# A fused two-block vision tower: feature-major tokenizer and FFNs, summed mixture of experts, products summed by TensorE

**Profile.** One profiled execution on the slowest core, in us unless ns is written; L12 is line 12 of the kernel. 1 busy time (PEld: TensorE's weight loads), 2 busy tenths in 40 slices (PEclk: granted clock), 3 DMA queues, 4 the chain that ended last, 5 costly groups with the idle time before them and its releaser, 6 DMA issues.

```text
span 150.8 us, 2130 instructions; the slowest of 8 cores (146.4 to 150.8 us)
## 1 busy us (share of the span) xinstructions
PE 133.8 (89%) x778; PEld 80.2 (53%) x778; DVE 72.4 (48%) x201; ACT 48.3 (32%) x126; POOL 32.8 (22%) x48
## 2 busy tenths in 40 slices
PE   5598897999899999896599897989999999999990
PEld 4254563536634665575378664434564565464350
DVE  0001653500574104498712667864467939945603
ACT  3001441352473341211220226245431832641320
POOL 8210200100100001246300490060014303501701
PEclk9999999999999999999956999999999999999998
DMA  4899999999999999999976000010001001000000
GB/s 114 157 289 337 323 348 328 341 342 341 337 289 294 347 335 356 341 299 349 339 168 147 26 0 0 14 49 0 0 0 52 11 2 49 10 0 4 0 0 20
DMA packets 7243, 25.47 MB, mean 169 GB/s; under 512 B 1317, under 2 KB 2425, under 8 KB 5881
## 3 DMA queue, kind: packets, MB, share of 16 engines
q1 hardware_dynamic: 6800, 25.11, 52.6%
q10 hardware_dynamic: 434, 0.24, 0.8%
HBM read 24.61 MB, written 0.07 MB: 164 GB/s over the span
## 4 chain that ended last, share of the span: by engine, by line
PE 59%; DVE 16%; issue 8%; DMA 6%; POOL 4%; SPq 3%; ACT 2%; POOLq 0%; DVEq 0%; ACTq 0%
PE f_bank L509 7%; PE a_bank L509 6%; PE a_bank L674 5%; PE f_bank L860 5%; DMA w<-in_weights 4%; PE f_bank L877 3%; PE a_bank L548 2%; SPq L426 2%; POOL rstd L438 2%; PE f_bank L526 2%; PE a_bank L630 2%; DMA w<-w 2%; PE a_bank L526 2%; PE s_bank L522 2%; PE s_bank L844 2%
## 5 line engine op out<-in xcount | busy, mean ns | idle before, releaser
L438 POOL TENSOR_TENSOR rstd<-var_eps,minus_half 72x1 f32<-72x1 f32 x14 | 8.1, 583 | 99.5 <-DVE var_eps L1220 93.9
L877 PE MATMUL f_bank<-w,hid 128*72 128x256 f32 x64 | 15.5, 382 | 0.0
L1218 DVE BATCH_NORM_STATS2 stats<-a_bank 72x6 f32<-72x256 f32 x4 | 1.7, 428 | 24.2 <-PE a_bank L674 8.4
L509 PE MATMUL a_bank<-w,xt 128*72 128x256 f32 (+1 forms) x40 | 12.8, 445 | 0.5 <-ACT xt L1026 0.5
L860 PE MATMUL f_bank<-w,x 128*72 128x512 f32 x24 | 11.0, 597 | 0.2 <-ACT x L1135 0.2
L509 PE MATMUL f_bank<-w,xt 128*72 128x512 f32 (+1 forms) x28 | 10.2, 505 | 0.9 <-DVE xt L1237 0.6
L877 PEld LDWEIGHTS f_bank<-w,hid 128*72 128x72 f32 x64 | 8.6, 143 | 3.8
L674 PE MATMUL a_bank<-w,scratch 128*72 128x256 f32 x36 | 8.3, 380 | 0.1
L509 PEld LDWEIGHTS a_bank<-w,xt 128*72 128x72 f32 x40 | 5.8, 153 | 4.4 <-issue 2.8
L548 PE MATMUL a_bank<-w,scratch 128*72 128x256 f32 x12 | 5.6, 640 | 2.6 <-DMA w<-in_weights 2.6
L993 ACT ACTIVATE z<-centred,rstd 72x128 f32<-72x128 f32 x5 | 2.0, 401 | 18.3 <-POOL rstd L438 18.3
(11 more groups left out here) (264 smaller groups left out, 260.3 us busy)
## 6 DMA issues: line engine op xcount, KB each, us to landing
w<-in_weights SPq DMA_DIRECT2D x10, 1024.0 KB, 25.2
w<-in_weights SPq DMA_DIRECT2D x6, 768.0 KB, 20.6
w<-in_weights SPq DMA_DIRECT2D x8, 512.0 KB, 16.8
w<-in_weights SPq DMA_DIRECT2D x12, 256.0 KB, 17.0
w<-in_residuals SPq DMA_DIRECT2D x1, 1440.0 KB
w<-w SPq DMA_DIRECT2D x18, 36.0 KB
kc<-in_constants SPq DMA_DIRECT2D x1, 279.0 KB, 7.6
scratch<-in_patches ACTq DMA_DIRECT2D x3, 72.0 KB, 6.1
```

The costliest lines, as they stand in the source:

```text
L438: nc.gpsimd.tensor_tensor(rstd[:, n:n + 1], var_eps[:, n:n + 1], minus_half[:], ALU.pow).then_inc(rstd_ready, 1)
L509: last = nc.tensor.matmul(o, lhs[:, k], weight(name, k, n, cols), start=start and k == 0, stop=stop and k == kn - 1)
L877: product = nc.tensor.matmul(o, hid[:, k], weight(f"e{e}_down", k, D, slice(0, D)), start=k == 0 and not last, stop=k == FB - 1)
```

**Old kernel.**

| what | before |
|---|---|
| time, median of 3 runs | 152.52 us (152.5 to 153.76) |
| the profiled execution's span, core 0, the slowest | 150.8 us |
| PE busy | 133.8 us (89%), 778 matmul instructions |
| DVE busy | 72.4 us (48%) |
| ACT busy | 48.3 us (32%) |
| POOL busy | 32.8 us (22%) |
| chain that ended last | PE 59%, DVE 16%, issue 8%, DMA 6%, POOL 4% |
| granted TensorE clock, 73 to 82 us | 0.62 (1.00 in every other stretch up to 93 us) |
| DMA, 7.6 to 73 us | 297 to 350 GB/s |

**Reference program.**

```python
h = silu(patches @ W1 + b1) @ W2 + b2                      # 768 -> 256 -> 256
n = layernorm(h)
x = n + linear_attention(ln(n, g1, be1))                   # elu+1 features, 16 heads of 16
h = h + x + gelu(ln(x, g2, be2) @ w1 + b1) @ w2 + b2       # 256 -> 1024 -> 256
n = layernorm(h)
gate = top4(softmax(n @ router.T))                         # 2 shared, 16 routed experts, 256 -> 128 -> 256
h = h + sum_s down_s(gelu(up_s(n))) + sum_r gate_r * down_r(gelu(up_r(n)))
# attention across the heads of each token, then a reshape that mixes tokens and heads
Q, K, V = (proj(W, b) for n_h_s_d)                         # [n, heads, tokens, 16]
scores = einsum('nqhd,nkhd->nhqk', Q, K) / 4
out = einsum('nhql,nlhd->nqhd', softmax(scores), V).reshape(n, s, e)
h = h + out @ Wo.T + bo
h = h + sum_e gate_e * encoder_layer_e(layernorm(h))       # four dense experts, top 2 gated per image
```

**Patch.** The tokenizer, the first FFN and the mixture hold 128 columns of weights in TensorE and stream the 72 tokens, so that hidden layers come out with features on the partitions and need no transpose; biases there are added by the activation. Each routed expert's down projection goes to a place of its own in PSUM, and VectorE multiplies it by its gate and adds it to the residual. W1 is used in its three parts with warm-up matmuls between; the patches come in one transfer, the biases by ScalarE's queue, and the constants in two pieces. In the attention across heads VectorE's products of five queries are summed over the 16 features or keys by TensorE with the identity; GpSimd keeps three. The reshape is one group of matmuls of masked outputs with a table of places (`mix_at`, a new weight), then one copy. The residual rows come replicated from memory and are loaded before the second expert's weights. The numbers of warm-up matmuls change. The diff, cut to its core:

```diff
-WARM = {"load": 4, "norm0": 1, "norm1": 4, "norm2": 6, "heads": 8, "rest": 5, "pieces": 1, "rows": 2, "back": 2,
+WARM = {"load": 11, "part0": 5, "part1": 3, "norm0": 1, "y": 4, "norm1": 9, "norm2": 9, "norm3": 6, "scores": 1, "heads": 5, "rest": 1, "back": 2,
         "norm4": 8}
...
-KEY_SHARE, VALUE_SHARE = 3, 2
-PART = HALF // PARTS
...
+SUMMED = 5
+GROUP = 4
+SPAN = 5
+HALVES = 2
+MIX_COLUMNS = 2 * HALVES * 2 * IMG * SPAN + HALVES * IMG * 2 * TOK
...
+def mix_places():
+
+    first = np.zeros((P, 2, HALVES, IMG, 2, SPAN), np.float32)
+    for p in range(P):
+        b, i, s = p // FIRST, p % FIRST // TOK, p % FIRST % TOK
+        for odd in range(2):
+            first[p, odd, (odd + s // GROUP) % HALVES, i, b, (s + GROUP * odd) // (2 * GROUP)] = 1
+    rest = np.zeros((P, HALVES, IMG, 2 * TOK), np.float32)
+    for p in range(P):
+        at = TOK * (p // REST) + FIRST - TOK + p % REST
+        rest[p, at // GROUP % HALVES, IMG - 1, at // (2 * GROUP)] = 1
+    return np.concatenate([first.reshape(P, -1), rest.reshape(P, -1)], axis=1)
...
+            sp.dma_start(kc[:, K_IDENT:K_BLOCK], constants[:, K_IDENT:K_BLOCK]).then_inc(ident_dma, 16)
+            for _ in range(2):
+                load(next(names))
+            sp.dma_start(kc[:, K_BLOCK:], constants[:, K_BLOCK:]).then_inc(shape_dma, 16)
             for dst, src in ((rt, router), (gt, gate), (be2_rows, be2)):
                 sp.dma_start(dst[:], src).then_inc(gates_dma, 16)
             for name in names:
+                if name == "e1_qkv":
+
+                    sp.wait_ge(sum_full, 3)
+                    sp.dma_start(res_rows.rearrange("p a b c -> p (a b c)"), residuals).then_inc(residual_dma, 16)
...
+                    sp.wait_ge(sum_full, 4)
                 load(name)
 
-            sp.wait_ge(sum_full, 4)
-            sp.dma_start(res_rows.rearrange("p a b c -> p (a b c)"),
-                         residuals.rearrange("a b c -> (a b c)").partition_broadcast(T)).then_inc(residual_dma, 16)
...
-            cube = [P, HALF - KEY_SHARE, HEADS, HD]
+            cube = [P, HALF - SUMMED, HEADS, HD]
             pool.wait_ge(q_copied, 1)
             pool.wait_ge(first_copied, 1)
-            nc.gpsimd.tensor_tensor(heads_prod[:, a], q_sb[:, a].unsqueeze(2).to_broadcast(cube),
+            nc.gpsimd.tensor_tensor(heads_prod[:, on_pool], q_sb[:, on_pool].unsqueeze(2).to_broadcast(cube),
                                     k_sb.unsqueeze(1).to_broadcast(cube), ALU.mult).then_inc(pool_products, 1)
             pool.wait_ge(first_copied, 2)
 
             pool.wait_ge(heads_exp, 1)
-            for a in (slice(VALUE_SHARE, PART), slice(PART, HALF)):
-                cube = [P, a.stop - a.start, HD, HEADS]
-                nc.gpsimd.tensor_tensor(heads_prod[:, a], hs[:, a].unsqueeze(2).to_broadcast(cube),
-                                        v_sb.unsqueeze(1).to_broadcast(cube), ALU.mult).then_inc(pool_products, 1)
+            nc.gpsimd.tensor_tensor(heads_prod[:, on_pool], hs[:, on_pool].unsqueeze(2).to_broadcast(cube),
+                                    v_sb.unsqueeze(1).to_broadcast(cube), ALU.mult).then_inc(pool_products, 1)
+            pool.wait_ge(residual_dma, 16)
+            nc.gpsimd.tensor_tensor(bias1, bias1, bias2, ALU.add).then_inc(bias1_ready, 1)
...
-            stay_warm(a_bank[1], "load")
-            for k in range(KP):
...
+            stay_warm(f_bank[0], "load")
+            tok_bank = [a_bank[1], a_bank[0]]
+            pe.wait_ge(patch_dma, 16)
+            for part in range(W1_PARTS):
+                wait_weight(f"tok_w1{part}")
+                for c in range(C):
+                    for k in range(KW * part, KW * (part + 1)):
+                        last = nc.tensor.matmul(tok_bank[c][:, 0:T], w[:, D * k + P * c:D * k + P * (c + 1)], xp[:, k],
+                                                start=k == 0, stop=k == KP - 1)
+                    if part == W1_PARTS - 1:
+                        last.then_inc(tok_full, 1)
+                if part < W1_PARTS - 1:
+                    stay_warm(f_bank[0], f"part{part}")
             pe.wait_ge(row_dma, 16)
             pe.wait_ge(first_row_set, 1)
             add_bias(total, "tok_b2")
-            pe.wait_ge(ident_dma, 16)
-            pe.wait_ge(tok_copied, 1)
-            transpose_tokens(a_bank[1], z).then_inc(tok_t_full, 1)
...
-            add_bias(up_bank[0][0:T, :], "l0_b1", slice(0, BANK))
+            stay_warm(f_bank[1], "y")
...
-            def ffn_up(b, k):
-                last = nc.tensor.matmul(up_bank[b][0:T, :], xt[:, k], weight("l0_up", k, FF, slice(BANK * b, BANK * (b + 1))),
...
+            def ffn_up(j):
+                if j >= len(ffn_bank):
+                    pe.wait_ge(hid_ready, j - len(ffn_bank) + 1)
+                for k in range(C):
+                    last = nc.tensor.matmul(ffn_bank[j % len(ffn_bank)][:, 0:T],
+                                            weight("l0_up", k, FF, slice(P * j, P * (j + 1))), xt[:, k],
+                                            start=k == 0, stop=k == C - 1)
+                last.then_inc(up_full, 1)
+
+            def ffn_down(j):
+                pe.wait_ge(hid_ready, j + 1)
+                return nc.tensor.matmul(total, hid[:, j], weight("l0_down", j, D, slice(0, D)),
+                                        start=False, stop=j == FB - 1)
+
+
+            lead = 3
+            for j in range(lead):
+                ffn_up(j)
             add_residual(total, h[:])
             wait_weight("l0_down")
-            ffn_down(0, 2)
-            ffn_transpose(1)
-            ffn_down(2, FB).then_inc(sum_full, 1)
+            for j in range(FB):
+                if j + lead < FB:
+                    ffn_up(j + lead)
+                last = ffn_down(j)
+            last.then_inc(sum_full, 1)
...
-            moe_bank = [f_bank[0], f_bank[1], f_bank[2], a_bank[4], a_bank[0]]
-            for g, (_, n) in enumerate(UP_GROUPS):
+
+            def moe_up(e):
+
+                g, j = divmod(e, PER_BANK)
+                _, n = UP_GROUPS[g]
                 wait_weight(f"moe_up{g}")
-                project(moe_bank[g][0:T, 0:n * P], xt, f"moe_up{g}", n * P, slice(0, n * P)).then_inc(moe_up_full, 1)
-            moe_t_bank = [a_bank[1], a_bank[3], f_bank[0], f_bank[1], f_bank[2]]
...
+                if e % 2 == 0 and e >= 6:
+                    pe.wait_ge(moe_gelu, e // 2 - 2)
+                for k in range(C):
+                    last = nc.tensor.matmul(f_bank[e // 2 % 3][:, T * (e % 2):T * (e % 2 + 1)],
+                                            weight(f"moe_up{g}", k, n * P, slice(P * j, P * (j + 1))), xt[:, k],
+                                            start=k == 0, stop=k == C - 1)
+                if e % 2:
+                    last.then_inc(moe_up_full, 1)
+
+            def moe_down(e):
+
+                g, j = divmod(e, PER_BANK)
+                r = e - SHARED
                 wait_weight(f"moe_down{g}")
-                pe.wait_ge(moe_t_ready, g + 1)
-                for j in range(n):
...
+                pe.wait_ge(moe_gelu, e // 2 + 1)
+                if r in (6, ROUTED - 2):
+                    pe.wait_ge(router_exp, 1)
+                if 8 <= r < ROUTED - 2 and r % 2 == 0:
+                    pe.wait_ge(routed_summed, r - 6)
+                if r == ROUTED - 2:
+                    pe.wait_ge(routed_summed, 8)
+                product = nc.tensor.matmul(total if r < 0 else routed_place(r), act_t[:, e],
+                                           weight(f"moe_down{g}", j, D, slice(0, D)),
+                                           start=r >= 0, stop=r >= 0 or e == SHARED - 1)
+                if e == SHARED - 1:
+                    product.then_inc(shared_full, 1)
+                elif r == ROUTED - 1:
+                    product.then_inc(sum_full, 1)
+                elif r >= 0 and (r % 2 or r == ROUTED - 2):
+                    product.then_inc(routed_full, 1)
+
+            ahead = 6
+            for e in range(ahead):
+                moe_up(e)
+            for e in range(MOE):
+                if e + ahead < MOE:
+                    moe_up(e + ahead)
+                moe_down(e)
+
+
+            pe.wait_ge(routed_summed, ROUTED - 4)
             q_first, k_first, v_first = a_bank[0][:, 0:P], f_bank[1][:, 0:D], f_bank[2][:, 0:D]
             halves = [(slice(FIRST * b, FIRST * (b + 1)), slice(P * b, P * (b + 1))) for b in range(2)]
             for r, f in halves:
                 add_bias(q_first[r], "l1_qkv_b", f)
             add_bias(k_first, "l1_qkv_b", slice(D, 2 * D))
             add_bias(v_first, "l1_qkv_b", slice(2 * D, 3 * D))
-            qk_rest, v_rest = s_bank[:, 1], f_bank[0][:, 0:D]
-            add_bias(qk_rest, "l1_qkv_b", slice(0, 2 * D))
+            k_rest, q_rest_bank, v_rest = s_bank[:, 1, 0:D], f_bank[0][:, 0:D // 4], f_bank[0][:, 0:D]
+            quarters = [(slice(P // 4 * n, P // 4 * (n + 1)), slice(D // 4 * n, D // 4 * (n + 1))) for n in range(4)]
```

(217 more changed lines are left out.)

209 lines of the change are left out of this document (49 added, 160 removed).

**Forecast.** One chain was taken to set the end: TensorE projections, then short VectorE and ScalarE steps. Stage savings less 0.5 us for warming summed to 14.4 us, 152.5 to 138; predicted 138.2 us, range 134.5 to 142.5.

**Effect.** Faster: a run takes 5.1% less time than it did.

The changed kernel takes 144.7 us (median of 4 runs, 144.57 to 145.12) against 152.5 us for the kernel before; the ratio is 0.949, with a 95% interval of 0.943 to 0.955. The change makes the kernel 7.8 us faster, where 14.3 were forecast, and the time lies above the stated range. In some executions, whatever the kernel, the cores of one die are granted a lower clock than the others and the time is longer; such times are not compared with the rest.

A forecast was written before the change was run, and what follows sets the result against it.

The forecast's parts named there:

- The mixture: Mixture of experts: up matmuls fall from 7.8 to 4.7 us, 1.2 of transposes go, 1.0 given back; 3.2 us saved.
- VectorE's additions: End of the mixture: sixteen additions of about 0.45 us fit under TensorE's 12 us, with one last addition left over.
- The tokenizer: Tokenizer stage, ending at 15.0 us: no copy or transposes, half the columns streamed, full speed by about 6 us; 3.5 us saved.
- The first FFN: First FFN, 29.9 to 37.9 us: up half falls from 3.5 to 2.1, transposes go, Gelu table load ends last; 1.8 saved.
- The heads: Attention across heads, 58.0 to 81.9 us: reductions move to TensorE, transposing rounds become one product and copy; 6.4 us saved.
- Longer warming: After the norms: the longer warm-up matmuls outlast the norms a little; 0.5 us lost.
- The rival: Whole kernel: 128-column weight loads not hidden, TensorE at half speed for longer, about 155 us; slower by over 1%, chance 0.02.

**Why the direction was right and the size was not.**

The kernel is 7.8 us faster and not 14.3, because the mixture of experts, forecast to save 3.2 us, saves nothing, and four other terms were also off. With the mixture put back as it was, the kernel took 145.05 us against 144.7, and the mixture's stretch between two statistics 20.1 us against 20.5. What made the kernel faster is above all the attention across heads, 23.8 to 18.8 us in the median; with the heads alone put back, that stretch took 23.65 us again. The rest is the tokenizer, 1.1 us in the median and 2.3 on the slowest cores, and 0.65 us of the first FFN.

- **The mixture, 3.2 us forecast, -0.4 measured.** The failed step was the price of an up matmul that holds 128 columns of weights and streams 72 tokens. It was taken as 0.065 us from rows of transposes, said to have the same shape; the up matmuls took 0.113 us in an unbroken run and 0.10 between downs (the second projections of the experts). The transposes held their 128 columns on 72 partitions, but that is not the reason: loads of matmuls that hold just that took 189 ns, those of the ups 191, those of the transposes 141. With all ups holding 64 columns an unbroken run took 0.065 us each, and in the FFN halving the streamed tokens changed nothing: the load of the 128 held columns, not the stream of 72, sets the cost. The Trainium skill, "TensorE: Matmul & The Clock Gate", section "LDWEIGHTS (loading the stationary operand)", gives columns divided by 1.2 in nanoseconds, whatever the rows, from which an estimate of 107 ns follows for 128 columns; the 0.10 to 0.113 us agree, while the transposes' 0.065 us for 128 columns lie under it. So eighteen experts' ups take 7.6 us (28 instructions in 3.2 us, and eleven blocks of four at 0.40) and not 4.7, against 7.8 before. TensorE's work from the first up to the last down fell from 17.0 to 15.3 us, 1.1 of it by the transposes that went. The forecast's own terms give 3.3 us and not 3.2, which changes nothing.
- **VectorE's additions, said to fit under TensorE with one left over.** They fit while TensorE needs 0.83 us an expert; at the end it needs 0.43 and an addition 0.585, so the last ends 2.2 us behind the last product, where one addition was allowed for. With three of the sixteen left out the stretch fell by 1.03 us. The 0.585 were taken as 0.45: the addition itself takes 0.48, and the wait for the addition before, 0.10 us each time, had been left out.
- **The tokenizer, 3.5 us forecast, 2.3 on the slowest cores and 1.1 in the median.** Full speed from about 6 us was right, and with the first warm-ups put back to the old number the stage ended 1.4 us later in the median. Mis-sized was the starting point: the 15.0 us are core 0's, whose matmuls stayed at half speed for the whole tokenizer; the median core of the kernel before was through at 12.8 us. The end was forecast near 11.5 us and came at 11.65 in the median; on the slowest core after, the second part of W1 was there only at 8.7 us, and it ended at 12.7.
- **The first FFN, 1.8 us forecast, 0.65 measured.** The same mistaken price: eight blocks of ups cost 3.5 us, where 2.1 were forecast and 3.6 measured before. What was saved is the transposes. The table load, said to end last, was done by 28.4 us, over a microsecond before TensorE took the first hidden block.
- **The heads, 6.4 us forecast, 5.1 measured on the slowest cores.** The steps are as argued: the reductions went to TensorE, and the rounds of transposing and copying became one product and one copy. Their prices were not stated one by one, so which of them was too small stays open. Each sum over products takes TensorE 2.4 us, and not foreseen was that the values' projection stands behind the first of these sums, which kept VectorE waiting for about 0.7 us after the exponential. The forecast named the half speed at the last projection alone, but the clock was at half for longer, 0.50 from 70 to 78 us on a core of the kernel before. In the kernel before with two waits filled by warm-ups it stayed up on three cores and the stretch took 21.2 us, so about 2.6 us of the gain is clock and 2.4 us fewer steps.
- **Longer warming, 0.5 us forecast to be lost, none measured.** From the statistics behind the linear attention to the first up of the FFN it is 2.9 us before and after, from those behind the FFN to the first up of the mixture 3.1.
- **The rival, unhidden loads of 128 columns and a longer half clock, near 155 us.** Its first half came true in a mild form, the load being the longer of the two but overlapped with the stream. Its second did not: the mean granted clock is 0.998 to 1.000 on all cores.

**What to carry to other kernels.**

For a short matmul compare the columns held with the columns streamed, and take the price from a matmul and not from a transpose: turning 72 held tokens and 128 streamed columns an expert into 128 held and 72 streamed removed the transposes but hardly any matmul time in the ups, 7.8 to 7.6 us. When partial sums move to another engine, compare the two rates in the last stretch, where the producer has nothing else to do, and count the wait between dependent instructions. Look at every core before a stage is priced, since the slowest one may hold a delay that the others do not have, and try filling the waits that let the clock fall: in the kernel before, eight more warm-up matmuls gave 1% without any other change. Then look behind the stretch, too: in the profiled execution three cores gained 2.6 us there and lost 1.2 to 3.8 us further on.

**What the hardware showed that was not expected.**

- Turns between 64 and more held columns cost more than they save. 28 instructions that held 128 and 64 columns in turn took 0.16 us each, against 0.113 with 128 throughout; blocks of 64-column ups between 72-column downs each had 0.38 us without a load before them, while blocks of 128-column ups between the same downs had 0.07.
- The 64 small matmuls of a sum over products, 64 by 64 held and 80 columns streamed on two diagonal quarters of the array, took 2.43 us, 0.038 each. The trace has them start in pairs, one of each quarter, 7 ns apart, and a pair takes about 0.07 us. At the 0.43 us that the downs' two instructions of 256 columns take, 80 columns are estimated at 0.067 us, so the two quarters work side by side at the price of one.
- The time at which a core reaches full speed scattered in the kernel before: at 13 us core 0 still took 1.95 us for the four instructions that took seven other cores 1.05 us, from starts between 10.7 and 12.5 us. With the heads' stretch, 22.5 to 24.3 us, the same kernel on the same chip has spans from 146.4 to 150.8 us in one execution.
